# Slot weights, carried values and key scores as plain fp32 matmuls by head on 64 array rows

## What was changed

The key scores, the slot weights and the products with carried values, all of contraction depth 64 for one head, are no longer split into parts nor done for two heads at once with zeros. Each is a plain fp32 matmul of one head, whose operands lie on partitions 0 to 63 (first head) or 64 to 127 (second head), and the two heads write to different PSUM banks. They stand in one group for each cell: weights of this cell, carried values, key scores of the next cell, whose query and key projections now come ahead of the group. The key scores are masked into a tile of their own (ws_t), one cell ahead. The high and low parts of the queries, keys, slots, softmax weights and carried values are gone, with the instructions that made them. On VectorE the inverse of the next cell's sums now comes ahead of the masking of the weights. The key transposes are three blocks instead of four, and the PSUM banks of the transposes are fixed.

```diff
-        def pair_blocks(pe, half, done):
-
-            for c in (2 * half, 2 * half + 1):
+        def head_blocks(banks, keys, queries, done):
+
+            for c in range(CH):
                 t = tokens(c)
-                last = split_product(
-                    SB[half][:, (c % 2) * 2 * P:(c % 2 + 1) * 2 * P].rearrange("p (h t) -> p h t", h=2),
-                    [((lhs_hi[:, t], lhs_lo[:, t]), (bd_hi[:, :, t], bd_lo[:, :, t]))])
-            last.then_inc(done, 1)
+                for h, own_rows in enumerate((slice(0, DK), slice(DK, P))):
+                    mm = nc.tensor.matmul(banks[h][:, t], keys[own_rows, t], queries[own_rows, t],
+                                          start=(c == 0), stop=True, skip_group_check=True)
+                    if c == CH - 1:
+                        mm.then_inc(done, 1)
+
+        def scores_ahead(pe, m):
+
+            pe.wait_ge(q_done, m.count(1, 1))
+            pe.wait_ge(k_done, m.count(1, 1))
+            head_blocks([PB[p_turn(m.shifted(-1), use)[0]] for use in ("a0", "a1")], k_t, q_t, scores)
...
-            turned(pe, cell, "k", [k_t[:, tokens(c)] for c in range(CH)], k_turned)
+            turned(K_BANK, [k_t[:, tokens(c)] for c in range(CH - 1)], k_turned)
...
             running_keys(1)
 
-            pe.wait_ge(q_done, cell.count(1, 1))
-            if not first(cell):
-
-                pe.wait_ge(y_done, cell.count(2 * CH, 0))
-            pe.wait_ge(q_lo_done, cell.count(1, 1))
-            pe.wait_ge(k_lo_done, cell.count(1, 1))
-            pair_blocks(pe, 0, scores)
-            pair_blocks(pe, 1, scores)
-            running_keys(2)
             pe.wait_ge(rz_done, cell.count(1, 1))
-            turned(pe, cell, "rz", [rz_t[:, tokens(c)] for c in range(CH)], rz_turned)
+            turned(RZ_BANK, [rz_t[:, tokens(c)] for c in range(CH)], rz_turned)
             if not first(cell):
                 turned_y(pe, cell, 0)
-
+            running_keys(2)
+
+            pe.wait_ge(scores_masked, cell.count(2, 2))
...
             if not last:
                 feature_proj(pe, nxt, 0, s_proj)
+                feature_proj(pe, nxt, 1, q_proj)
+                feature_proj(pe, nxt, 2, k_proj)
...
-            pe.wait_ge(pz_lo_done, cell.count(1, 1))
-            pe.wait_ge(e_lo_done, cell.count(1, 1))
-            pair_blocks(pe, 0, weights)
-            pair_blocks(pe, 1, weights)
+            pe.wait_ge(pz_t_done, cell.count(1, 1))
+            pe.wait_ge(k_tok_done, cell.count(1, 1))
+            head_blocks(SB, e, pz_t, weights)
+            pe.wait_ge(hv_kept, cell.count(CH - 1, CH - 1))
+            for c in range(1, CH):
+                for h in range(2):
+                    rows_own = slice(h * M, (h + 1) * M)
+                    nc.tensor.matmul(O_BANK[h][:, c * DV:(c + 1) * DV], pz_t[rows_own, tokens(c)],
+                                     hv[rows_own, c - 1, :], start=(c == 1), stop=True, skip_group_check=True)
             if not last:
-                feature_proj(pe, nxt, 1, q_proj)
-                feature_proj(pe, nxt, 2, k_proj)
+                scores_ahead(pe, nxt)
...
             pe.wait_ge(v_done, cell.count(CH, CH))
-            for half in range(2):
-                pe.wait_ge(weights_masked, cell.count(2, half + 1))
-                for c in (2 * half, 2 * half + 1):
-                    o = (OB, SB[0])[half][:, (c % 2) * VW:(c % 2 + 1) * VW]
-                    if c > 0:
-                        pe.wait_ge(hv_kept, cell.count(CH - 1, c))
-                        split_product(o, [((pz_t_hi[:, c, :], pz_t_lo[:, c, :]),
-                                           (hv_hi[:, c - 1, :], hv_lo[:, c - 1, :]))])
-                    for h in range(2):
-                        mm = nc.tensor.matmul(o[:, h * DV:(h + 1) * DV], w_t[:, c, h, :],
-                                              v_tok[:, c, h * DV:(h + 1) * DV],
-                                              start=(c == 0), stop=True, skip_group_check=True)
+            pe.wait_ge(weights_masked, cell.count(2, 2))
+            for h in range(2):
+                for c in range(CH):
+                    mm = nc.tensor.matmul(O_BANK[h][:, c * DV:(c + 1) * DV], ww_t[:, c, h, :],
+                                          v_tok[:, c, h * DV:(h + 1) * DV],
+                                          start=False, stop=True, skip_group_check=True)
                 mm.then_inc(values, 1)
...
             if not last:
                 slots_vector(dve, nxt)
                 sums_vector(dve, nxt)
-            masked(dve, cell, 0, weights, weights_masked)
-            masked(dve, cell, 1, weights, weights_masked)
+                inverse_vector(dve, nxt)
             if last:
-                for n in range(KT):
+                car.prep_low(dve, 0, PREP[0])
+            weights_kept(dve, cell, 0)
+            weights_kept(dve, cell, 1)
...
             if not last:
-                inverse_vector(dve, nxt)
-            if not last:
-                queries_low(dve, nxt)
+                scores_kept(dve, nxt, 0)
+                scores_kept(dve, nxt, 1)
```

More of the change, by code:

```diff
@@ L46, in count, with p_turn @@
         return fixed if self.j is None else self.j * (per_cell * B) + fixed
-P_USES = ["vg0", "vg1", "wo0", "wo1", "wo2", "wo3", "vg2", "vg3", "s", "q", "k"]
-T_USES = ["e", "k", "rz", "y0", "y1", "pz"]
-def turn(cell, use, uses, start):
+P_USES = ["vg0", "vg1", "wo0", "wo1", "wo2", "wo3", "vg2", "vg3", "s", "q", "k", "a0", "a1"]
+AHEAD = ("s", "q", "k", "a0", "a1")
+def p_turn(cell, use):
     def order(number):
         if number == 0:
-            return [u for u in uses if u[:2] != "wo" and u[0] != "y"]
+            return [u for u in P_USES if u[:2] != "wo"]
         if number == CELLS:
[L62 to L68, removed]
+            return [u for u in P_USES if u[:2] == "wo"]
+        if number == CELLS - 1:
+            return [u for u in P_USES if u not in AHEAD]
+        return P_USES
+    line = [(-1, u) for u in AHEAD]
     line += [(n, u) for n in range(cell.b + 1) for u in order(n)]
@@ L72, in turn @@
     return at % 2, None if n is None else (cell.shifted(n - cell.b), before)
[L75 to L80, removed]
 class Carried:
@@ L242, in attention @@
         rz_t = sb("rz_t", [P, T])
-        bd_hi, bd_lo = sb("bd_hi", [P, 2, T], F32R), sb("bd_lo", [P, 2, T], F32R)
-        lhs_hi, lhs_lo = sb("lhs_hi", [P, T], F32R), sb("lhs_lo", [P, T], F32R)
         k_t = sb("k_t", [P, T])
         e_tok = sb("e_tok", [P, CH, 4, M])
[L251 to L259, removed]
+        k_tok = sb("k_tok", [P, CH - 1, P])
+        rz_tok = sb("rz_tok", [P, CH, P])
+        hk = sb("hk", [P, CH - 1, P])
+        hv = sb("hv", [P, CH - 1, DV])
+        pz_t = sb("pz_t", [P, T])
+        ws_t = sb("ws_t", [P, CH, 2, P])
         ok = sb("ok", [P, CH, 2, M])
@@ L272, in attention @@
         y = sb("y", [P, CH, 2, DV])
-        w_t = sb("w_t", [P, CH, 2, P])
+        ww_t = sb("ww_t", [P, CH, 2, P])
         q_t = sb("q_t", [P, T])
@@ L292, in attention @@
         XB = bank("xb")
-        XTB = [SB[0], SB[1], OB, XB]
+        XTB = [SB[1], SB[0], OB, XB]
+        E_BANK, K_BANK, RZ_BANK, Y_BANK, PZ_BANK = TB[0], SB[1], TB[0], (TB[1], TB[0]), TB[1]
+        O_BANK = (OB, TB[1])
         x_in = [sem(f"x_in{b}") for b in range(B)]
@@ L322, in attention @@
         scores_masked, weights_masked = sem("scores_masked"), sem("weights_masked")
-        hk_kept, hv_hi_done, hv_kept = sem("hk_kept"), sem("hv_hi_done"), sem("hv_kept")
+        hk_kept, hv_kept = sem("hk_kept"), sem("hv_kept")
         ok_scaled, top_done, ok_less_top, exp_done = (
@@ L376, in attention @@
         bank_v0, bank_v1 = [PB[p_turn(Cell(None, CELLS - 1), use)[0]] for use in ("vg2", "vg3")]
-        PREP = [bank_v0, bank_v1, TB[0], TB[1], SB[1], XB, bank_v0, bank_v1]
-        X1 = [SB[1], XB, OB, SB[0]]
+        PREP = [bank_v0, bank_v1, TB[0], XB, SB[1], SB[0], bank_v0, bank_v1]
+        X1 = [SB[1], SB[0], XB, OB]
         def first(cell):
@@ L458, in cell_gpsimd @@
                     split_low(pool, J, i)
-            if not last:
-                keys_low(pool, cell.shifted(1))
             pool.wait_ge(ovar_done, cell.count(1, 1))
@@ L476, in _ @@
             pool.wait_ge(const_done, 3)
-            keys_low(pool, Cell(None, 0))
             cell_gpsimd(pool, Cell(None, 0))
@@ L516, in keys_scalar @@
             act.wait_ge(k_proj, m.count(1, 1))
-            nc.scalar.activation(k_t[:], PB[bk][:], ACT.Copy)
-            nc.scalar.activation(lhs_hi[:], PB[bk][:], ACT.Copy).then_inc(k_done, 1)
+            nc.scalar.activation(k_t[:], PB[bk][:], ACT.Copy).then_inc(k_done, 1)
         def values_scalar(act, cell, c):
@@ L536, in y_high @@
             prev = cell.shifted(-1)
-            bk, _ = t_turn(cell, f"y{half}")
             act.wait_ge(y_turned, prev.count(2, half + 1))
-            nc.scalar.activation(yt_hi[:, half, :, :, :].rearrange("p c h t -> p (c h t)"), TB[bk][:],
```

(159 more changed lines are left out.)

18 lines of the change are left out of this document (3 added, 15 removed).

## The computation

```python
z = jax.lax.cumlogsumexp(s, axis=2)
g = jnp.exp(jnp.concatenate([z[:, :, :1], z[:, :, :-1]], axis=2) - z)
p = jnp.exp(s - z)
...
def step_k(hk, x):                       # per token
    hk = hk * g_t[:, :, None, :] + k_t[..., None] * p_t[:, :, None, :]
    return (hk, jnp.einsum('bhk,bhkm->bhm', q_t, hk))
pvT = jax.nn.softmax(okT, axis=-1)       # weights over the 64 slots
def step_v(hv, x):
    hv = hv * g_t[..., None] + p_t[..., None] * v_t[:, :, None, :]
    return (hv, jnp.einsum('bhm,bhmv->bhv', pv_t, hv))
...
o = o * jax.lax.rsqrt(jnp.mean(jnp.square(o), axis=-1, keepdims=True) + EPS) * g_norm_weight
o = o * (g * jax.nn.sigmoid(g))
return o.reshape(b, t, VALUE_DIM) @ Wo
```

## Baseline

| | before |
|---|---|
| time, median of 3 (lowest to highest) | 1411.91 us (1408.75 to 1413.75) |
| span of the profiled execution | 1402.9 us |
| TensorE busy | 1370.4 us (98%) |
| TensorE weight loads | 1197.8 us (85%) |
| VectorE busy | 951.8 us (68%) |
| ScalarE busy | 567.3 us (40%) |
| GpSimd busy | 336.4 us (24%) |

### Its profile

One profiled execution on the slowest core, in us unless ns is written; L12 is line 12 of the kernel. 1 busy time (PEld: TensorE's weight loads), 2 busy tenths in 40 slices (PEclk: granted clock), 3 DMA queues, 4 the chain that ended last, 5 costly groups with the idle time before them and its releaser, 6 DMA issues. The chain is left out here.

```text
span 1402.9 us, 21964 instructions
## 1 busy us (share of the span) xinstructions
PE 1370.4 (98%) x7904; PEld 1197.8 (85%) x7904; DVE 951.8 (68%) x1812; ACT 567.3 (40%) x1562; POOL 336.4 (24%) x302
## 2 busy tenths in 40 slices
PE   7999999999999999999999999999999999999998
PEld 6888888888888888888888888888888888878886
DVE  6666776676776677767766776776676767755644
ACT  5344433454344443444334443444344443512210
POOL 3222412233223312331124222331223221210000
PEclk9999999999999999999999999999999999999999
DMA  6000100001000100010001000010000200000000
GB/s 202 9 1 1 51 3 17 0 23 31 16 1 23 30 17 0 2 52 1 16 1 36 17 16 1 23 31 16 1 21 25 61 31 1 1 1 31 30 31 31
DMA packets 35304, 31.78 MB, mean 23 GB/s; under 512 B 7568, under 2 KB 28048, under 8 KB 35216
## 3 DMA queue, kind: packets, MB, share of 16 engines
q1 hardware_dynamic: 35216, 30.44, 7.3%
HBM read 26.24 MB, written 4.19 MB: 22 GB/s over the span
## 5 line engine op out<-in xcount | busy, mean ns | idle before, releaser
L914 PE MATMUL p<-wvg_hi,xt_hi 128*128 128x512 f32 x512 | 210.2, 411 | 0.0
L916 PE MATMUL p<-wvg_hi,xt_lo 128*128 128x512 f32 x512 | 201.2, 393 | 0.0
L915 PE MATMUL p<-wvg_lo,xt_hi 128*128 128x512 f32 x512 | 200.4, 391 | 0.0
L523 ACT ACTIVATE v_tok<-p 128x256 f32<-128x256 f32 x128 | 49.3, 385 | 309.0 <-PE p L916 309.0
L914 PE MATMUL p<-xt_hi,wsqk_hi 128*128 128x512 f32 x384 | 150.5, 392 | 1.4 <-DVE xt_lo L857 1.4
L915 PE MATMUL p<-xt_lo,wsqk_hi 128*128 128x512 f32 x384 | 150.2, 391 | 0.0
L916 PE MATMUL p<-xt_hi,wsqk_lo 128*128 128x512 f32 x384 | 149.4, 389 | 0.0
L454 POOL TENSOR_TENSOR v_lo<-v_tok,v_hi 128x256 fp32r<-128x256 f32 x96 | 84.3, 893 | 195.9 <-ACT v_hi L532 195.9
L434 POOL TENSOR_TENSOR lhs_lo<-k_t,lhs_hi 128x512 fp32r<-128x512 f32 x32 | 41.1, 1284 | 313.3 <-ACT lhs_hi L518 313.3
L916 PEld LDWEIGHTS p<-wvg_hi,xt_lo 128*128 128x128 f32 x512 | 96.3, 188 | 22.5
L915 PEld LDWEIGHTS p<-wvg_lo,xt_hi 128*128 128x128 f32 x512 | 97.0, 190 | 16.7
(11 more groups left out here) (215 smaller groups left out, 3431.1 us busy)
## 6 DMA issues: line engine op xcount, KB each, us to landing
acc<-in_L_attn_hidden_states SPq DMA_DIRECT2D x4, 1024.0 KB, 7.5
raw<-in_L_attn_Wv SPq DMA_DIRECT2D x32, 128.0 KB, 2.4
raw<-in_L_attn_Wg SPq DMA_DIRECT2D x32, 128.0 KB, 2.8
raw<-in_L_attn_Wo SPq DMA_DIRECT2D x16, 256.0 KB, 2.8
out<-acc SPq DMA_DIRECT2D x16, 256.0 KB, 2.3
raw<-in_L_attn_Ws SPq DMA_DIRECT2D x8, 256.0 KB, 2.6
raw<-in_L_attn_Wq SPq DMA_DIRECT2D x8, 256.0 KB, 2.8
raw<-in_L_attn_Wk SPq DMA_DIRECT2D x8, 256.0 KB, 4.6
```

The lines of the kernel that those rows point to most:

```text
L523: nc.scalar.activation(v_tok[:, c, :], PB[bk][:, 0:VW], ACT.Copy).then_inc(v_done, 1)
L914: nc.tensor.matmul(out_, lh, rh, start=(k == 0), stop=False)
L915: nc.tensor.matmul(out_, lh, rl, start=False, stop=False)
L916: last = nc.tensor.matmul(out_, ll, rh, start=False, stop=(k == n - 1))
```

## Timing with the edit

| | before | after |
|---|---|---|
| time, median of 4 (lowest to highest) | 1410.33 us (1407.97 to 1413.75) | 1372.94 us (1372.01 to 1373.8) |
| span of the profiled execution | 1402.9 us | 1370.4 us |
| TensorE busy | 1370.4 us | 1334.8 us (97%) |
| VectorE / ScalarE / GpSimd busy | 951.8 / 567.3 / 336.4 us | 810.3 / 459.9 / 255.0 us |

What follows compares the result with a forecast made beforehand. TensorE, busy 98% of the span, was taken as the bound over 32 cells. Overlap saves 2.0 us a cell, less 0.6 for switching and masks: 1.4 gained, 45 us, so 1367 us, range 1343 to 1427.

Steps and rivals of the forecast that it cites:

- run side by side: TensorE, the two heads' 64-row matmuls: 22 cost 2.42 us, a cell 2.0 us shorter, 64 us in all, 1348 us.
- one behind the other: Rival on TensorE: 22 matmuls cost 4.84 us, a cell 0.42 us longer, 1425 us; slower had 0.24.
- the relief of the others: VectorE, ScalarE and GpSimd get lighter, but off the path; no gain was counted for it.
- what the old matmuls cost: TensorE before, per cell: key scores 1.51 us, slot weights 1.51, three products with carried values 1.29 together; 4.31 in all.
- The allowance of 0.6 us a cell for entering, leaving and masks: TensorE, per cell: 0.6 us lost entering and leaving the 64-row group and waiting for masked weights, about a third of the gain.
- The wait for the masks: Two masks take 1.26 us on VectorE; TensorE has 1.54 us of other work to cover them; part of the 0.6.
- the key transpose left out: TensorE, per cell: one block of the key transposes gone, saving 0.11 us.

## Looking back

### Why the prediction was right

The prediction was 1367 us, faster; 1372.94 was measured.

- **The main cause.** The two heads' plain fp32 matmuls, on partitions 0 to 63 and 64 to 127, run side by side on TensorE. With the same matmuls all on partitions 0 to 63 the kernel took 1449.04 us and its group of 22 matmuls 5.10 us a cell; with the heads on different halves 1372.94 us and 2.65. The 64-row matmul isn't cheap by itself: alone on its rows it steps by 0.22 us, as on 128 rows. So side by side the 22 matmuls need 2.42 us, where the fp32r products that they replace took 3.94; one behind the other they would need 4.84 and lose. No row of the kernel before has a 64-row matmul, so that they would run side by side was expected and not read, with 0.71 for faster. The Trainium skill ("TensorE: Matmul & The Clock Gate", Part 3 on packing small matmuls) says that matmuls in different row groups run concurrently, and the trace agrees: both heads' records start at 718.07 us, then at 718.18.

- **TensorE is the limit, and the relief of the others is worth nothing.** The waits of TensorE from 50 to 1160 us, in the kernel before and in the one after, are one line each, the six edges of the loop over head pairs:

```profile
PE t L950 <- issue: 9.6, 6, 1.8
```

```profile
PE t L884 <- issue: 11.2, 6, 2.1
```

  No wait for VectorE, ScalarE or GpSimd stands there, before or after. With the whole relief kept but every matmul of the group on 128 rows the kernel took 1435.68 us, slower than before. Its cell of 38.11 us is what TensorE's own work adds up to: 37.26 before, less 3.94 for the old products and 0.11 for a key transpose, plus 4.91 for the group, gives 38.12. Nothing is left for the relief to have saved.

- **The step that was off in size: what the old matmuls cost.** The prediction took 4.31 us a cell for them: 1.51 for key scores, 1.51 for slot weights, 0.43 for each of three products with carried values. The trace of before has 1.43 for the slot weights (693.98 to 695.41), and one chunk of carried product and values takes 0.80 (701.24 to 702.04), of which the values' four records at 0.11 are 0.44 and the carried product 0.36. The first fp32r matmul behind a plain fp32 one has its start some 0.08 us early in the record, so an interval that begins with it is that much too long: the one at 702.04 us lasts 0.36, where one behind no plain fp32 matmul, as at 693.98, lasts 0.28. The key scores were read from such a start (673.24). The real sum is 2 x 1.43 + 3 x 0.36 = 3.94, 0.37 less than was taken.

- **The allowance of 0.6 us a cell for entering, leaving and masks was too large, and one of its two reasons was wrong.** The prediction set 0.6 us aside for entering and leaving the 64-row arrangement and for waiting on the masked slot weights. The group and what it does to its neighbours cost 2.85 us: 2.65 in the group, 0.09 ahead of it (the projections' step ends at 716.98, the group starts at 717.07), and 0.11 in the first eight value records behind it (1.00 against 0.89 for the next eight). Two heads side by side need 2.42, so 0.43 was lost. One more leaving and entering, by one full-row matmul put inside the group, cost 0.35 to 0.40. The group on 64 rows with nothing side by side made the cell 0.38 longer than the same group on 128 rows, where neither the 0.09 ahead nor the 0.11 behind appears. So nearly all of the 0.43 is entering and leaving. The Trainium skill ("TensorEngine Tiling (Array Packing)", Key Properties) says that a change of tiling mode drains TensorE. A cost of 0.35 to 0.40 us agrees with that; the drain itself no trace here shows. The wait for the masks was nil. In the kernel after they end at 719.55, and the first value matmul starts at 719.72:

```profile
718.26 1.29 DVE L643 TENSOR_TENSOR ww_t<-s,causal 128x512 f32<-128x512 f32 x2 [0.52 <-PE s L911]
```

  With each head's values waiting for that head's mask alone, every step stayed as it was.

- **The sum again.** 3.94 - 2.85 + 0.11 for the key transpose left out = 1.20 us a cell, and the trace has 37.26 - 36.05 = 1.21. The prediction had 1.4: 0.37 too much for the old matmuls, against 0.17 too much for the losses. That the two errors partly cancelled was luck.

- **Outside the cells** the profiled execution lost some of it: 32.5 us by span, against 37 to 39 from cells. The loop edges wait 1.6 us longer in all, and at two of them TensorE's clock fell. Granted clock (the column behind POOL) behind the edge at 209.6 us, in the kernel after:

```profile
209.60:211.00 1.40, 1.36 (x7) 1.36 (x8) 0.07 (x1) 0.21 (x1) 1.20 (x1) 0.50 0.81 238
211.00:213.00 2.00, 2.00 (x7) 1.61 (x6) 2.00 (x8) 0.88 (x2) 0.00 (x0) 0.51 0.00 0
213.00:215.00 2.00, 2.00 (x12) 1.66 (x11) 0.09 (x1) 0.03 (x1) 0.00 (x0) 1.00 0.00 0
```

  0.50 is the lower of the two levels, 1.2 GHz. The cell with it took 37.61 us instead of 36.05. The profile of before shows no such cell behind a loop edge. The timed difference is 37 us all the same. Time and span of one execution differ by 1.7 us after (1372.1 and 1370.4) and by 1.8 in an execution of the kernel before (1406.59 and 1404.8), but the median of 1410.33 lies 7.4 above the profiled span of 1402.9. So about 5 of the 37 us stand in neither trace: the profiled execution of the kernel before seems to have been a faster one than those timed, and how these spent their 1408 to 1414 us stays open. On another occasion it took 1405.62 us, and the kernel after with the masks waited for by head, whose cells are no different, 1369.34: 36 us less.

### What to carry to other kernels

Where a product has a contraction depth of 64 and comes in independent pairs, put one on partitions 0 to 63 and the other on 64 to 127, with outputs in different banks (whether the banks matter was not tried): 22 plain fp32 matmuls then took 2.65 us instead of 5.10, 2.85 with what they cost their neighbours, and beat 3.94 us of fp32r products padded with zeros to 128 rows. Collect all such matmuls in one stretch, as each leaving and entering cost 0.35 to 0.40 us, and ask whether TensorE is the limit before counting what other engines save. To price a group of matmuls, measure from a point in the steady run to another, not from the first record behind a change of type.

### What the hardware showed unasked

- Row halves keep queues of their own. With all of one head's matmuls ahead of the other's in program order the group grew by 0.76 us, not by the 2.2 expected if only neighbours in program order could run side by side, and a later matmul on the first half started (733.21 us) before earlier ones on the second (733.31 to 733.53). What sets the 0.55 us by which the second half began later (732.65 against 732.10) was not tried.
- A gap at a loop edge can be followed by TensorE's clock at its lower level, 1.6 us lost each time: behind gaps of 2.07 and 2.06 us it was so in the kernel after, behind one of 2.11 us it wasn't, and before, with gaps of at most 1.83 us, it never was. The length of the gap alone doesn't decide it: the clock fell behind a gap of 1.88 us in the kernel with the masks waited for by head, and not behind one of 2.16 in the kernel with one head after the other. What does stays open.
